# Attention over heads: the stores of the rotated queries and keys move from SyncE's queue to GpSimd's

## What was changed

GpSimd issues the store of each rotated tile itself, right after the addition that makes it and a wait for that addition. SyncE's program loses the four stores; the rest of its order stays. The semaphores of the stores are now told apart by chunk parity as well as by buffer, and GpSimd's wait for a free buffer is written in them.

```diff
-        rotation_made, rotation_stored = st.sem("rotation_made"), [st.sem("rotation_stored0"), st.sem("rotation_stored1")]
+        rotation_made, rotation_stored = st.sem("rotation_made"), [[st.sem(f"rotation_stored{n}{b}") for b in range(2)] for n in range(2)]
...
-            def store_rotated(n, r):
-                done = 4 * n + r
-                m = r % 2
-                sp.wait_ge(rotation_made, done + 1)
-                sp.dma_start((k_dram, q_dram)[r // 2][m * P:(m + 1) * P, n * CHUNK:(n + 1) * CHUNK],
-                             rotated[:, done % 2, :]).then_inc(rotation_stored[done % 2], DMA)
-
             def load_queries_keys(n):
                 for b in range(2):
-                    sp.wait_ge(rotation_stored[b], (n + 1) * 2 * DMA)
+                    sp.wait_ge(rotation_stored[n % 2][b], (n // 2 + 1) * 2 * DMA)
...
-                if it + 2 < CHUNKS:
-                    for r in range(4):
-                        store_rotated(it + 2, r)
                 if 0 <= it + 1 < CHUNKS:
                     load_queries_keys(it + 1)
+                if 0 <= it + 1 < CHUNKS:
                     load_values(it + 1)
...
-                if done >= 2:
-                    pool.wait_ge(rotation_stored[b], done // 2 * DMA)
+                if r >= 2:
+                    pool.wait_ge(rotation_stored[n % 2][b], (n // 2 * 2 + 1) * DMA)
+                elif n:
+                    pool.wait_ge(rotation_stored[(n - 1) % 2][b], ((n - 1) // 2 + 1) * 2 * DMA)
                 pool.tensor_tensor(rotated[:, b], rot_a[:, b], rot_b[:, b], ALU.add).then_inc(rotation_made, 1)
+                pool.wait_ge(rotation_made, done + 1)
+                m = r % 2
+                pool.dma_start((k_dram, q_dram)[r // 2][m * P:(m + 1) * P, n * CHUNK:(n + 1) * CHUNK],
+                               rotated[:, b, :]).then_inc(rotation_stored[n % 2][b], DMA)
```

## The computation

```python
def _L1_attn_b_ref(x, Wq, bq, Wdown, bdown, Wup, bup, Wout, bout):
    q = x @ Wq + bq
    kv = (x @ Wdown + bdown) @ Wup + bup
    q = q.reshape(B, T, H, Dh)
    k, v = jnp.split(kv.reshape(B, T, H, 2 * Dh), 2, axis=-1)
    q, k = apply_rope(q), apply_rope(k)
    att = jnp.einsum('bthd,btgd->bthg', q, k) / jnp.sqrt(jnp.float32(Dh))
    att = jax.nn.softmax(att, axis=-1)
    out = jnp.einsum('bthg,btgd->bthd', att, v)
    return out.reshape(B, T, D) @ Wout + bout
...
x = x + _L1_attn_b_ref(_layernorm(x, axis=-1), ...)
```

## Where the time went without the edit

| | |
|---|---|
| median of 3 runs | 6129.4 us (6126.48 to 6133.82) |
| the profiled execution: its own time, its span | 6120.13 us, 6118.2 us |
| busy share of the span: PE, DVE, ACT, POOL | 90%, 62%, 45%, 14% |
| DMA queue q1 / q10 / q0 | 276.31 / 14.95 / 25.18 MB |
| `k_by_feature`, `q_by_feature` <- `rotated` | 16 issues each on SyncE, 256 KB each, 2.1 and 2.0 us to landing |
| `q_block`, `k_block` loads | 64 issues each, 64 KB each, 4.5 and 4.6 us to landing |

### One profiled run, no edit

How to read it: one execution, slowest core, us unless ns; L and a number is a source line. 1 busy time by engine, 2 the same in 40 slices (tenths; PEclk the granted TensorE clock), 3 DMA queues, 4 the chain that set the end, 5 groups by cost and what they waited for, 6 DMA issues and landing times. The chain is left out here.

```text
span 6118.2 us, 169541 instructions
## 1 busy us (share of the span) xinstructions
PE 5480.8 (90%) x63596; PEld 3161.8 (52%) x63596; DVE 3789.3 (62%) x6796; ACT 2732.2 (45%) x5442; POOL 871.9 (14%) x667
## 2 busy tenths in 40 slices
PE   6599999999997896899999999987989798967889
PEld 3235555555553564255555555544656455634445
DVE  5698888989891316788888888823234562234422
ACT  1047777777775122176767777771222111111211
POOL 1497920000000013000000000000123110021100
PEclk9779999999998898699999999998999899978889
DMA  5412210100101215101001010003110111035610
GB/s 179 139 58 75 75 41 21 32 30 23 34 6 57 85 45 163 39 20 34 26 27 31 22 34 20 20 18 105 38 38 7 67 38 43 31 81 123 132 57 28
DMA packets 301665, 327.15 MB, mean 53 GB/s; under 512 B 90704, under 2 KB 262992, under 8 KB 292176
## 3 DMA queue, kind: packets, MB, share of 16 engines
q1 hardware_dynamic: 263504, 276.31, 15.6%
q0 software_dynamic: 4064, 25.18, 1.2%
q10 hardware_dynamic: 33312, 14.95, 1.1%
HBM read 204.43 MB, written 111.42 MB: 52 GB/s over the span
## 5 line engine op out<-in xcount | busy, mean ns | idle before, releaser
L357 DVE TENSOR_REDUCE a_piece_max<-a_first_ps 128x1 f32<-128x512 f32 (+3 forms) x4608 | 2643.3, 641 | 492.0 <-PE a_first_ps L240 459.3
L329 ACT ACTIVATE a_exps<-a_second_ps 128x512 f32<-128x512 f32 (+3 forms) x4608 | 2242.0, 567 | 1111.5 <-PE a_second_ps L240 1107.8
L240 PE MATMUL a_first_ps<-a_k_rows,a_q_rows 96*32 96x512 bf16 (+3 forms) x18432 | 2065.1, 378 | 138.9 <-DMA a_v_cols<-v_cols 99.0
L240 PE MATMUL a_second_ps<-a_q_rows,a_k_rows 98*32 98x512 bf16 (+3 forms) x18432 | 1895.0, 365 | 37.1 <-ACT a_exps L329 26.3
L276 PE MATMUL a_acc_ps<-a_exps,a_v_cols 128*32 128x512 f32 (+3 forms) x9216 | 1246.7, 561 | 2.6 <-issue 2.2
L240 PEld LDWEIGHTS a_first_ps<-a_k_rows,a_q_rows 96*32 96x32 bf16 x18432 | 686.3, 96 | 778.8 <-DVE a_piece_max L357 401.8
L240 PEld LDWEIGHTS a_second_ps<-a_q_rows,a_k_rows 98*32 98x32 bf16 x18432 | 738.1, 97 | 595.3 <-ACT a_exps L329 274.6
L1040 PE MATMUL f_up_ps<-f_xt,f_wi 128*128 128x512 f32 x896 | 409.7, 600 | 6.3 <-DMA f_bias_out<-in_L_ffn_down_bias_dram 6.3
L276 PEld LDWEIGHTS a_acc_ps<-a_exps,a_v_cols 128*32 128x32 f32 x9216 | 358.6, 110 | 99.4 <-ACT a_exps L329 5.0
L894 POOL MEMSET m_spread<- 16x256 f32 x2 | 0.6, 302 | 2817.0 <-POOLq L2241 2817.0
L1051 PE MATMUL f_y_ps<-f_wd,f_act_t 128*128 128x256 f32 x1792 | 392.1, 379 | 0.0
(11 more groups left out here) (227 smaller groups left out, 4739.5 us busy)
## 6 DMA issues: line engine op xcount, KB each, us to landing
v_cols<-p_v_tiles SPq DMA_DIRECT2D x16, 1024.0 KB, 6.8
a_v_cols<-v_cols SPq DMA_DIRECT2D x32, 512.0 KB
f_raw<-x SPq DMA_DIRECT2D x32, 512.0 KB, 4.5
q_parts<-p_parts SPq DMA_DIRECT2D x32, 384.0 KB, 2.7
k_parts<-p_parts SPq DMA_DIRECT2D x32, 384.0 KB, 2.7
a_q_rows<-q_parts SPq DMA_DIRECT2D x32, 384.0 KB
a_k_rows<-k_parts SPq DMA_DIRECT2D x32, 384.0 KB
x<-f_y SPq DMA_DIRECT2D x24, 512.0 KB, 3.2
```

The source lines that it names most:

```text
L240: done = pe.matmul(out[c:c + 32], left[:, c:c + 32], right, start=start, stop=stop, tile_position=(0, c))
L329: nc.scalar.activation(exps[:, t % NE, start:BANK], second_ps[:, t % NS, start:BANK], ACT.Exp, scale=HD ** -0.5).then_inc(exp_ready, 1)
L357: nc.vector.reduce_max(piece_max[:, qt, piece:piece + 1], first_ps[:, j % FS, 0:width], AX.X).then_inc(first_read, 1)
```

## Timing with the edit

The kernel now needs 1.3% less time.

The kernel with the change took 6052.8 us (median of 4 runs, 6050.61 to 6062.02), the kernel before beside it 6131.61 us. The ratio is 0.9874, 95% interval 0.9857 to 0.9891: faster by 67 to 88 us. The profiled execution took 6062.02 us, its span is 6060.1 us.

What follows compares the result with a forecast made beforehand. The prediction took the attention stage to be bound by a loop through SyncE's in-order queue, then by values and raw tile. Six iterations at 7.5 us (45 us) plus about 9 us for the first load, 54 us, gave 6075 us, range 6058 to 6095.

Steps and rivals of the forecast that it cites:

- The loads can start when the fourth score block ends: In the head-attention stage, next query and key loads start near 5594 instead of 5609.34, ending TensorE's 7.33 us wait.
- Values and raw tile become the new limit of the loop: In an attention iteration, value and raw-tile loads bound the loop once query and key loads move; statistics start at 5619.25.
- 5.11 + 5.56 = 10.7: After the fourth result block: values take 5.11 us to issue, then 5.56 us from their end to VectorE's statistics.
- 7.5 us in each of the six iterations, 45 us in all: Gain claimed for each of the six iterations that both store and attend: 7.5 us, 45 us together.
- The same 7.5 us in the other five: The 7.5 us gain per iteration, claimed alike for all six iterations that both store and attend.
- 8.8 us: In one attention iteration of 50.1 us, VectorE's statistics start at 5619.25 instead of 5628.05, 8.8 us earlier.
- 1.3 us: Estimated deduction per iteration, for ScalarE's result stores and the table loads behind the raw tile coming near the path.
- About 9 us for the first load: The attention stage's first query and key load moves ahead in the same way, gaining about 9 us more.
- Sum 54 us: Whole gain forecast in the attention stage: 45 us from six iterations and about 9 us from the first load.
- GpSimd pays 0.60 us per issue, off the path: Four GpSimd store issues per iteration, 0.60 us each; only the last delays normalisation, under 1 us, inside TensorE's slack.
- The feared 10 us per store: Slower case: descriptor writing holds GpSimd some 10 us per store, losing about 2 us per iteration: 6142 us; slower 0.04.

## Looking back

### Why the prediction had the cause right and its sum too small

The kernel with the change took 6052.8 us, where 6075 us (6058 to 6095) were forecast. The main cause of the measured gain is the order of SyncE's queue: the loads of the next queries and keys no longer stand behind stores that wait for the end of the rotation. The stage that attends over heads went from 461.92 to 396.94 us by it. Two runs show the cause from both sides. With the stores on GpSimd but SyncE's loads held until the rotation was done, the kernel took 6119.86 us against 6121.07 us of the kernel before (ratio 0.9999). With all stores on SyncE and only their place changed, two ahead of the query and key loads and two behind, it took 6060.52 us, 10 us more than the changed kernel in the same comparison (6050.21 us).

The steps of the prediction, one by one:

- *The loads can start when the fourth score block ends.* Right: they start 0.11 us after it instead of 15.1 us, and TensorE's wait for the keys, 54.2 us over the six iterations that both store and attend, is gone.
- *Values and raw tile become the new limit of the loop.* Not borne out. The raw tile, the rows of x that VectorE's statistics read, does come about when it was forecast: from the end of the fourth result block to the statistics 10.2 us pass (5579.98 to 5590.19), forecast were 5.11 + 5.56 = 10.7. VectorE still waits for it, 18.2 us in the six iterations. But of this only 0.3 us reach TensorE, as a wait for the exponentials that VectorE's next work leads to; before it was 10.6 us. TensorE is busy in 230.77 of the 243.30 us of the six iterations (95%; before, in 234.41 of 298.90, 78%), and 11.5 us of the rest are a wait for the copy of the turned tile, which ScalarE makes behind eight stores of results. So TensorE's own work, and not the raw tile, fills the iteration now. How much would be gained without ScalarE's stores in front of that copy was not tried.
- *7.5 us in each of the six iterations, 45 us in all.* This is the term of the sum that failed: it priced the first iteration like the others. From one chunk's first scores to the next chunk's, the first went from 53.47 to 35.40 us, a gain of 18.1 us; the six together gave 55.5 us. The prediction let the first query load move ahead in the warm-up (the two iterations before the first scores), but not what stood behind it in the queue: the raw tile of chunk 3 came in the warm-up too, so VectorE's statistics were done before the scores, and TensorE was busy in 34.69 of the 35.40 us. With only that tile held back until the first scores, TensorE waited 4.56 us for the exponentials and the first iteration took 42.17 us. That is 6.8 of the missing 10.6 us. The other 3.8 us were not separated by a run; the kernel before waited 12.5 us for the keys at the end of that iteration, 8.3 us on average in the other five, which fits.
- *The same 7.5 us in the other five.* On average that is what they gave, 49.09 less 41.59 us, but part of the agreement is luck. The prediction read 8.8 us from one iteration and took off 1.3 us as an estimate. That iteration lasted 50.1 us, 1.0 us longer than the average of the five, and the 8.8 us rest on a limit that is not the one that holds; the 1.3 us are about that difference. Of the reason given for them, ScalarE's stores near the path, the trace shows the wait for the turned tile, but not a cost of 1.3 us.
- *About 9 us for the first load.* Right: the first scores come 78.76 instead of 87.84 us after the stage's start, 9.1 us earlier.
- *Sum 54 us.* The stage gave 65.0 us in the first profile of the changed kernel and 64.2 us in a second one. With 65.0 us the forecast would have been 6064 us. The medians differ by more, 78.8 us in the first comparison and 70.9 us in the second. The remaining 14 and 7 us are not the change's as far as any profile shows: the rest of the program, the same code in all six profiles, took between 5647.9 and 5663.2 us, and nearly all of that variation lies ahead of the stage. So the stage explains why the sum was too small; that the time fell just below the range is due to variation elsewhere as well.
- *GpSimd pays 0.60 us per issue, off the path.* Right: 0.56 to 0.63 us, and 0.30 us of waiting ahead of it. Normalisation waits 1.45 us for GpSimd instead of 0.50 us, inside TensorE's slack. The feared 10 us per store, which would have ended slower, did not come.

The Trainium skill says, in DMA: Bandwidth & Descriptors, section "Issuing engines are not separate DMA queues", that issuing from several engines saves only the time that the sequencer takes to issue. The run with the stores on GpSimd and the loads held (6119.86 us against 6121.07) agrees on what the issue itself is worth: no measurable difference from the kernel before. What the change freed was the waiting in front of the issue: here the semaphore wait of a store held all that SyncE's program issues after it.

The same page of the Trainium skill, section "Specifications", gives GpSimd's path a longer time to the first byte, about 1 us against 0.6 us. The traces agree in direction: issued by GpSimd the stores landed after 2.3 to 2.9 us (medians of four profiles), issued by SyncE after 2.0 to 2.2 us (two profiles).

### What to carry to other kernels

When a load starts late though its buffer is free, look at what stands ahead of it in the same issuing queue and what that waits for; in this kernel a store that waited for late work blocked every load behind it. Moving the store to the engine that makes the data, or moving it behind the loads in the old queue, gives nearly the same: of the 65.0 us that the stage gained, the order alone, with all stores left on SyncE, brought 57.8 us; the other queue alone, with the loads held as before, brought nothing (464.73 us instead of 461.92). When a queue is unblocked, follow all that stands behind the first load, warm-up included: here the first iteration gained 18.1 us, more than twice the 7.5 us of a steady one. And ask again which engine fills the loop afterwards: a late load that an engine still waits for is not the limit if TensorE is busy in 95% of the time.

### What the runs showed of the hardware

TensorE's granted clock rose with the shorter iterations, which the sum had not counted; TensorE's busy time fell by 3.6 us with it. Stretch of the six iterations, its length in us; busy us and instructions of TensorE, its weight loads, VectorE, ScalarE, GpSimd; granted clock, DMA share, GB/s. The kernel before:

```profile
5470.50:5769.40 298.90, 234.41 (x2040) 130.38 (x2040) 127.94 (x243) 57.97 (x100) 51.12 (x41) 0.87 0.58 121
```

The kernel after:

```profile
5467.00:5710.30 243.30, 230.77 (x2041) 127.98 (x2040) 124.59 (x234) 60.27 (x102) 65.08 (x65) 0.96 0.67 140
```

The clock still falls in the steady iterations of the kernel after, around the first projection, which follows a wait for ScalarE. There it is 0.54, close to the lower of its two levels, 1.2 GHz:

```profile
5590.60:5594.30 3.70, 3.63 (x8) 0.78 (x12) 2.85 (x11) 0.63 (x3) 0.00 (x0) 0.54 0.49 129
```

In the run with the stores on SyncE in another order the same four matmuls ran at 2.4 GHz:

```profile
5634.70:5636.80 2.10, 1.99 (x8) 0.60 (x12) 1.54 (x6) 0.06 (x1) 0.00 (x0) 1.00 0.91 227
```

They took 3.58 us in the one and 1.93 us in the other, after waits of nearly the same length (1.57 and 1.69 us). Two iterations that follow each other in the run with the raw tile held back show what the fall costs:

```profile
5579.05:5618.43 39.38, 37.78 (x345) 21.76 (x344) 21.96 (x43) 9.89 (x17) 11.03 (x11) 1.00 0.75 162
5618.43:5659.26 40.83, 39.35 (x346) 22.01 (x345) 21.93 (x43) 9.93 (x17) 11.04 (x11) 0.96 0.74 155
```

At a granted clock of 1.00 throughout, the iteration is 1.45 us shorter and TensorE's busy time 1.57 us. This is enough to explain why two iterations of the kernel with the stores on SyncE took 40.3 us and those of the changed kernel 41.0 us. What kept the clock up is not shown.
